# Two graph convolutions: 17 of 25 destination blocks as a dense product, the edges of the other nodes gathered by GpSimd and summed chunk by chunk

## The diff under test

The dense product is made for blocks 0 to 16 alone (nodes 0 to 8703), in both convolutions; the adjacency is still built and stored for all blocks. The edges of the other nodes, chunks 285 to 415 (131 chunks of 512 edges, four indirect DMAs of 128 rows for each), are gathered from `tab_h`, and in the second convolution from `tab_q`, into eight buffers. VectorE builds the selection matrix four chunks ahead (`match_far`, edges of dense nodes masked out), TensorE sums a chunk in four fp32 matmuls of 64 columns (`sum_far`), eight chunks among the matmuls of each dense block from the second on, and VectorE adds the two halves to `acc` (`add_far`). The node groups of the far nodes get a third place per block (`slot` 2); of the 49 groups four come after the last dense block. Own rows are loaded by ScalarE's queue instead of GpSimd's.

```diff
+JD = 17
+AHEAD = 4
+GATS = 8
+FAR = 1000000.0
...
-    JB = SG2 // 2
+    N0 = JD * BD
+    FIRST_FAR = JD * (BD // SN)
+    SLOTS = BD // SN + 1
+    C0 = CH * N0 // n_nodes - AHEAD
+    NGC = CH - C0
+    SLOT2_FROM = JD + 2 - (SG - FIRST_FAR)
+    NSEQ = SG
+    DENSE_TURNS = (NGC - 1) // RING
...
+        own_rows = [by_block(node_mem(first_, SB * D)) for first_ in (512, 640, 1728)]
+        far_sum = hT[0:D, 1, 0:SN]
...
+        gat_c, free_c = (zone[:, first_:first_ + width_] for first_, width_ in
+                         ((2 * AW + 2 * TL * D, GATS * TL * D), (free_at[0], AHEAD * TL * W)))
+        gat_c = gat_c.rearrange("p (s k c) -> p s k c", s=GATS, k=TL)
+        sel_c = free_c.rearrange("p (s k c) -> p s k c", s=AHEAD, k=TL)
+        masked = free_c[:, 0:NGC * TL]
+        rel_at = 2 * AW + 2 * TL * D + GATS * TL * D
+        rel_g = zone[:, rel_at:rel_at + NGC * TL // 2].bitcast(BF16)
...
+        def slots_of(i):
+            return [slot for slot in range(SLOTS)
+                    if (slot < 2 and 1 <= i <= JD) or (slot == 2 and SLOT2_FROM <= i <= JD + 1)]
+
+        def group_of(i, slot):
+
+            return i * 2 + (slot - 2) if slot < 2 else i + (FIRST_FAR - SLOT2_FROM)
+
+        def turn_of(i, slot):
+
+            if isinstance(i, int) and i < SLOT2_FROM:
+                return 2 * (i - 1) + slot
+            if isinstance(i, int) and i > JD:
+                return NSEQ - 1
+            return i * 3 + (2 * (SLOT2_FROM - 1) - 3 * SLOT2_FROM + slot)
...
+        def far_number(s_, i, u):
+
+            return i * RING + (s_ * NGC + u - RING)
+
+        def far_slot(s_, u, ring):
+            return (s_ * NGC + u) % ring
...
+        def chunks_in(i):
+            return 0 if isinstance(i, int) and i == 0 else NGC - (JD - 1) * RING if isinstance(i, int) and i == JD else RING
+
+        def far_at(s_, u):
+            return bank(2 + far_slot(s_, u, 2))[:, SN:SN + W]
+
+        def turned_at(slot):
+            return bank(slot)[:, 0:SB * D] if slot < 2 else bank(1)[:, SN:SN + SB * D]
+
+        def each_turn(eng, turn):
+
+            for i in range(SLOT2_FROM):
+                turn(i, i % 2)
+            with eng.Fori(0, (JD - 1 - SLOT2_FROM) // 2) as pairs_:
+                for n in range(2):
+                    turn(pairs_ * 2 + (SLOT2_FROM + n), n)
+            for i in range(JD - 1, JD + 2):
+                turn(i, i % 2)
...
-            def load_own(j):
-
-                pool.dma_start(own4, tab_h[bass.ds(j * BD, BD), :].rearrange("(k p) c -> p k c", p=P128)).then_inc(own_in, 16)
+            def gather_far(s_, table):
+
+                for k in range(NGC):
+                    number = s_ * NGC + k
+                    if number >= GATS:
+                        pool.wait_ge(far_summed, number - GATS + 1)
+                    for n in range(TL):
+                        nc.gpsimd.indirect_dma_start(
+                            out=gat_c[:, number % GATS, n, :], out_offset=None, in_=table,
+                            in_offset=bass.IndirectOffsetOnAxis(ap=src_i[:, (C0 + k) * TL + n:(C0 + k) * TL + n + 1], axis=0),
+                        ).then_inc(far_in[number % GATS], 16)
 
             gather_rest(0, tab_h)
-            with pool.Fori(0, JB) as j:
-                load_own(j)
-                wait_flow(pool, conv_of, "settled", 0, of_group(j, 1))
-                pool.sem_inc(pool_turn, 1)
-            pool.wait_ge(conv_of.sems["stored"], SG2 * conv_of.adds["stored"] + 16)
+            pool.wait_ge(split, XQ)
+            gather_far(0, tab_h)
+            pool.wait_ge(conv_of.sems["stored"], NSEQ * conv_of.adds["stored"] + 16)
             gather_rest(1, tab_q)
+            gather_far(1, tab_q)
...
+            ahead_of = late[:, 0:NGC - 3 * RING]
+            order(nc.vector.scalar_tensor_tensor(out=ahead_of, in0=base_n[:, 3 * RING:NGC],
+                                                 scalar=float(N0 - 2 * SN + (WAIT_TURNS - 1) * SN),
+                                                 in1=first_f[:, C0 + 3 * RING:CH], op0=ALU.add, op1=ALU.subtract))
+            order(nc.vector.tensor_reduce(out=flag[:, EARLY], in_=ahead_of, axis=AX.X, op=ALU.max))
+            order(nc.vector.scalar_tensor_tensor(out=flag[:, EARLY], in0=first_f[:, C0:C0 + 1], scalar=float(1 - N0),
+                                                 in1=flag[:, EARLY], op0=ALU.add, op1=ALU.max))
...
+            def match_far(s_, i, u):
+
+                number = far_number(s_, i, u)
+                k = i * RING + (u - RING)
+                if isinstance(k, int) and k >= NGC:
+                    k -= NGC
+                at_ = rel_g[:, k * TL:(k + 1) * TL] if isinstance(k, int) else rel_g[:, bass.ds(k * TL, TL)]
+                nc.vector.tensor_tensor(sel_c[:, far_slot(s_, u, AHEAD)], at_.unsqueeze(2).to_broadcast([P128, TL, W]),
+                                        iota_w[:, :].unsqueeze(1).to_broadcast([P128, TL, W]), ALU.is_equal) \
+                    .then_inc(far_matched, 1)
+
+            def add_far(s_, i, u, base):
+
+                number = far_number(s_, i, u)
+                dve.wait_ge(far_summed, number + 1)
+                if not isinstance(number, int):
+                    dve.sem_inc(dve_turn, 1)
+                into = acc[0:D, bass.ds(base, W)]
+                for n in range(2):
+                    if not isinstance(number, int) or 2 * number + n > 0:
+                        dve.wait_ge(far_added, number * 2 + n)
+                    nc.vector.tensor_tensor(into, into, far_at(s_, u)[n * D:(n + 1) * D, :], ALU.add).then_inc(far_added, 1)
+                if not isinstance(number, int) or number + AHEAD < 2 * NGC:
+                    match_far(s_, i, u + AHEAD)
+
+            def mask_far():
+
+                cols = rel[:, C0 * TL:CH * TL]
+                order(nc.vector.tensor_tensor(masked.rearrange("p (c k) -> p c k", k=TL), cols.rearrange("p (c k) -> p c k", k=TL),
+                                              base_f[:, C0:CH].unsqueeze(2).to_broadcast([P128, NGC, TL]), ALU.add))
+                order(nc.vector.tensor_scalar(masked, masked, float(N0), flag[:, IS_BAD2], ALU.is_lt, ALU.max))
+                order(nc.vector.scalar_tensor_tensor(out=rel_g, in0=masked, scalar=FAR, in1=cols, op0=ALU.mult, op1=ALU.add))
+                for u in range(AHEAD):
+                    match_far(0, 1, u)
...
-            def conv_block(j, even):
-                sum_block(0, j, even)
-                for half_ in range(2):
-                    hidden(j, half_)
-                    rows_q(j, half_)
-
-            def out_block(j, even):
-                sum_block(1, j, even)
-                for half_ in range(2):
-                    result(j, half_)
-
-            for s_, one_block in enumerate((conv_block, out_block)):
-                if s_ == 1:
-                    dve.wait_ge(sum_order, 6 * JB + 6)
-                rest_of_sums(s_, RC)
-                with dve.Fori(0, JB // 2) as i:
-                    for even in range(2):
-                        one_block(i * 2 + even, even)
-                if JB % 2:
-                    one_block(JB - 1, 0)
+            DONE = {0: [(lambda i: hidden(i, 0), 0), (lambda i: rows_q(i, 0), 2), (lambda i: hidden(i, 1), 3), (lambda i: rows_q(i, 1), 4),
+                        (lambda i: hidden(i, 2), 5), (lambda i: rows_q(i, 2), 7)],
+                    1: [(lambda i: result(i, 0), 0), (lambda i: result(i, 1), 1), (lambda i: result(i, 2), 4)]}
+
+            def conv_turn(s_):
+
+                def turn(i, even):
+                    if isinstance(i, int) and i == 0:
+                        return
+                    if not isinstance(i, int) or i <= JD:
+                        sum_block(s_, i - 1, 1 - even)
+                    chunks = chunks_in(i) if not isinstance(i, int) or i <= JD else 0
+                    bases = bases_of(mybir.EngineType.DVE, i * RING + (C0 - RING), chunks) if chunks else []
+                    slots = slots_of(i) if isinstance(i, int) else list(range(SLOTS))
+                    for u in range(RING):
+                        if u < chunks:
+                            add_far(s_, i, u, bases[u])
+                        for n, (piece, after_) in enumerate(DONE[s_]):
+                            if after_ == u and n * SLOTS // len(DONE[s_]) in slots:
+                                piece(i)
+                return turn
+
+            rest_of_sums(0, RC)
+            mask_far()
+            each_turn(dve, conv_turn(0))
+            dve.wait_ge(sum_order, 6 * JD + 6)
+            order(nc.vector.memset(acc[0:D, N0:NP], 0.0))
+            rest_of_sums(1, RC)
+            each_turn(dve, conv_turn(1))
...
+            def load_own(i, slot):
+                act.dma_start(own_rows[slot], tab_h[bass.ds(group_of(i, slot) * SN, SN), :].rearrange("(k p) c -> p k c", p=P128)) \
+                   .then_inc(own_in[slot], 16)
+
+            def take_far(s_, i, slot):
+
```

(187 more changed lines are left out.)

73 lines of the change are left out of this document (36 added, 37 removed).

## The computation

```python
def _L3_gnn_ref(x, edge_index, W1_l, b1, W1_r, W2_l, b2, W2_r):
    def _sage_conv(x, edge_index, W_l, b, W_r):
        src, dst = (edge_index[0], edge_index[1])
        msgs = x[src]
        agg = jax.ops.segment_sum(msgs, dst, num_segments=x.shape[0])
        cnt = jax.ops.segment_sum(jnp.ones((edge_index.shape[1],), x.dtype), dst, num_segments=x.shape[0])
        mean = agg / jnp.clip(cnt, 1.0)[:, None]
        return mean @ W_l + b + x @ W_r
    h = jax.nn.relu(_sage_conv(x, edge_index, W1_l, b1, W1_r))      # 64 -> 128
    return _sage_conv(h, edge_index, W2_l, b2, W2_r)                # 128 -> 64
...
h = jnp.maximum(_layernorm(x, axis=-1), 0.0)
x = x + _L0_gnn_ref(h, edge_index, edge_attr_64, ...)
h = jnp.maximum(_layernorm(x, axis=-1), 0.0)
x = x + _L1_gnn_ref(h, ..., src, dst, edge_type_8)
h = jnp.maximum(_layernorm(x, axis=-1), 0.0)
x = x + _L2_gnn_ref(h, src, dst, edge_attr_8, ...)
h = jnp.maximum(_layernorm(x, axis=-1), 0.0)
x = x + _L3_gnn_ref(h, edge_index, ...)
```

## The kernel as it stood

| | |
|---|---|
| median of 3 runs | 8276.61 us (8276.49 to 8277.53) |
| span of the profiled execution | 8279.9 us |
| mean granted TensorE clock | 0.895 of full speed |
| busy share of the span: TensorE, VectorE, ScalarE, GpSimd | 88%, 64%, 44%, 50% |
| first convolution (dense blocks) | to about 7380 us |
| second convolution | from 7412 us to the end |
| DMA, 7500 to 8250 us | 192 GB/s, 65% of the 16 engines' time |

### One profiled run, no edit

One profiled execution on the slowest core, in us unless ns is written; L12 is line 12 of the kernel. 1 busy time (PEld: TensorE's weight loads), 2 busy tenths in 40 slices (PEclk: granted clock), 3 DMA queues, 4 the chain that ended last, 5 costly groups with the idle time before them and its releaser, 6 DMA issues.

```text
span 8279.9 us, 178658 instructions
## 1 busy us (share of the span) xinstructions
PE 7285.9 (88%) x38368; PEld 3643.4 (44%) x38529; DVE 5307.0 (64%) x17475; ACT 3662.1 (44%) x6185; POOL 4143.2 (50%) x4668
## 2 busy tenths in 40 slices
PE   6999999957777777777679999999998999999999
PEld 5777777623333333333334444444443444444443
DVE  7888888857878888887757777777776111111111
ACT  5999999735555555555523333333332000000000
POOL 4333333267777777777667777777773000000000
PEclk9999999966767767666689999999999999999999
DMA  4333333433333333333222222222223555556665
GB/s 124 96 96 96 96 97 97 138 100 95 94 94 93 94 96 95 93 95 92 86 54 61 61 61 61 61 61 61 61 61 89 168 167 169 167 168 191 191 192 173
DMA packets 873402, 878.35 MB, mean 106 GB/s; under 512 B 219483, under 2 KB 694600, under 8 KB 873256
## 3 DMA queue, kind: packets, MB, share of 16 engines
q1 hardware_dynamic: 720119, 732.67, 28.1%
q0 software_dynamic: 115440, 129.86, 8.0%
q10 hardware_dynamic: 37760, 14.89, 0.7%
HBM read 650.07 MB, written 227.66 MB: 106 GB/s over the span
## 4 chain that ended last, share of the span: by engine, by line
PE 62%; DVE 13%; issue 11%; POOL 5%; ACT 3%; DMA 2%; DVEq 2%; SPq 1%; ACTq 0%; POOLq 0%; another core or an unknown queue 0%
PE ps L2346 13%; PE ps L2351 7%; PE ps L2223 6%; PE ps L2022 6%; POOL zone L954 5%; PE ps L2040 4%; PE ps L2047 4%; PE ps L2187 4%; PE ps L2215 3%; DVE zone L1567 2%; DVE zone L1284 2%; DVE zone L1569 2%; DMA zone<-tab_msg,idx 2%; PE ps L2242 2%; PE ps L2208 1%
## 5 line engine op out<-in xcount | busy, mean ns | idle before, releaser
L954 POOL DMA_INDIRECT zone<-tab_msg,idx x1664 | 1908.0, 1147 | 526.8 <-issue 455.0
L954 POOL DMA_INDIRECT zone<-tab_u,idx x1664 | 1594.8, 958 | 584.8 <-issue 482.0
L1889 ACT ACTIVATE zone<-ps 128x792 fp8e4<-128x792 f32 x1600 | 1257.5, 829 | 868.2 <-PE ps L2187 864.9
L2187 PE MATMUL ps<-zone 128*128 128x396 bf16 x3200 | 1111.3, 449 | 353.3 <-ACT zone L1889 190.9
L1284 DVE TENSOR_TENSOR zone<-ps,zone 128x512 f32<-128x512 f32 x1664 | 1063.8, 686 | 366.9 <-PE ps L2215 232.4
L2346 PE MATMUL ps<-zone 128*128 128x512 fp8e4 x4900 | 1154.2, 381 | 23.2 <-DMA zone<-adj 14.1
L2022 PE MATMUL ps<-zone 128*128 128x64 f32 (+1 forms) x6656 | 826.9, 279 | 240.1 <-DMA zone<-tab_msg,idx 236.2
L1569 DVE TENSOR_SCALAR zone<-tT,zone 128x392 bf16<-128x392 f16 x3200 | 1026.3, 321 | 0.0
L2223 PE MATMUL ps<-zone,w_bas 128*64 128x512 f32 x3328 | 899.4, 619 | 0.0
L2022 PEld LDWEIGHTS ps<-zone 128*128 128x128 f32 (+1 forms) x6656 | 728.6, 190 | 383.9 <-issue 364.1
L1567 DVE TENSOR_SCALAR zone<-tT,zone 128x128 bf16<-128x128 f16 x3200 | 807.4, 252 | 3.7 <-PE ps L2187 0.3
(11 more groups left out here) (306 smaller groups left out, 9762.7 us busy)
## 6 DMA issues: line engine op xcount, KB each, us to landing
zone<-adj SPq DMA_DIRECT2D x350, 768.0 KB, 4.6
adj<-zone SPq DMA_DIRECT2D x200, 784.0 KB
zone<-in_dst_row SPq DMA_DIRECT2D x832, 128.0 KB, 2.6
zone<-in_ea_T SPq DMA_DIRECT2D x416, 128.0 KB, 2.5
zone<-src_lin SPq DMA_DIRECT2D x3264, 0.5 KB
zone<-adj SPq DMA_DIRECT2D x50, 896.0 KB, 4.7
tab_msg<-zone SPq DMA_DIRECT2D x104, 256.0 KB, 2.1
zone<-tab_msg,idx POOLq DMA_INDIRECT x1664
```

The source lines that it names most:

```text
L954: nc.gpsimd.indirect_dma_start(out=gat(e, u)[:, k, :], out_offset=None, in_=table, in_offset=bass.IndirectOffsetOnAxis(ap=idx[:, u, k:k + ...
L1889: nc.scalar.activation(staging[m % 2][:, :, at_ * 2 * WN:(at_ + 1) * 2 * WN].rearrange("p b (w d) -> p w b d", w=2), pair_[:, :, 0:CX].rea ...
L2187: mm(bank(4 + w % 4)[:, 0:CX], hot_lo[w % HOTS], hot_hi[w % HOTS], start=True, stop=True) \
```

## Forecast, written ahead of the run

The prediction took TensorE to bound both convolutions: 8276.6 - 538 (dense blocks) + 197 (gathered chunks) + 27 (exposed node work) = 7963 us. It named 7970 us, range 7915 to 8050.

## Timing with the edit

The edit saved 4.4% of the run time.

| | before | after |
|---|---|---|
| median | 8277.07 us | 7909.77 us (4 runs, 7907.48 to 7911.44) |
| ratio | | 0.9556, 95% interval 0.9542 to 0.9569 |
| span of the profiled execution | 8279.9 us | 7909.9 us |
| first convolution, first dense matmul to last node product | 1046.8 us | 858.2 us |
| second convolution, first dense matmul to the end | 867.7 us | 686.1 us |

A forecast was written before the change was run, and what follows sets the result against it.

The forecast's parts named there:

- TensorE bounds the convolutions: Both convolutions: TensorE is busy nearly all the time and sets it; GpSimd, VectorE and ScalarE mostly wait for it.
- each removed dense block is worth its length: Both convolutions: 8 dense blocks fewer in each, at 33.6 us a block, take 538 us off TensorE's path.
- node work exposed at the two ends: Node groups after the last dense block: net +17 us in the first convolution, about +10 us in the second.
- A gathered chunk costs TensorE 0.75 us: Both convolutions: 131 chunks more in each, one seen at 0.63 us, taken as 0.75 us, add 197 us.
- GpSimd's 655 us of gathers hide under TensorE's 676 us in the second convolution: Second convolution: 524 gathers at 1.25 us nearly tie with TensorE's need; eight buffers should cover it.
- A gather beside the adjacency traffic may be slowed: Convolutions: beside 170 to 190 GB/s of adjacency loads a gather may cost more than the interaction stage's 1.25 us.
- The strongest way to slower: Both convolutions: gathers at 1.8 us or more make GpSimd the pace, about 8290 us; slower overall had 0.05.
- the tie: Second convolution: GpSimd's gathers at 655 us against TensorE's some 676 us, called nearly a tie.

## Review

### Why the prediction had the direction right and the amount wrong

The main cause of the outcome is the dense work taken from TensorE. With the work for the gathered chunks left out altogether and everything else of the change in place, the kernel took 7764.2 us, 514 us less than the kernel before; the chunks give 145.5 us of that back, and 7909.8 us results. Point by point:

- **TensorE bounds the convolutions, and each removed dense block is worth its length.** Right. The forecast took out 16 blocks at 33.6 us and gave back 27 us for node work exposed at the two ends, 511 us in all; without chunks 514 us were measured. By convolution it was 248 us where 252 were forecast, and 266 where 259 were, so the sum is closer than its parts. The node groups exposed behind the first convolution's dense blocks were also as forecast: four groups of about 12 us each, at the lower clock (granted 0.51 from 7168 to 7215 us), after two before.
- **A gathered chunk costs TensorE 0.75 us.** This is the step that failed, and it is nearly the whole miss. The 262 chunks were priced at 197 us and cost 145.5 us, 51 us less. (Another 7 us of the miss of 60 lie between the forecast's sum, 7963 us, and the 7970 us that were named.) In turns that TensorE paces, the difference with and without chunks is 0.42 us a chunk in the first convolution (48.58 - 45.20 us, eight chunks) and 0.49 us in the second (38.35 - 34.45 us). The price came from the one chunk that the kernel before already sums in this way (`sum_rest`, the pass over edges that the adjacency can't hold), whose eight records take 0.63 us, and was raised to 0.75 us without a row for the rest. But that chunk puts all four matmuls into the same 64 output partitions, as one sum, and the new code puts them alternately into the lower and the upper 64, as two sums. With the new code changed to one half and one sum, a chunk took 0.68 us instead of 0.45 us, and a turn 1.8 us more in both convolutions; that makes 0.65 us a chunk in the first ((50.40 - 45.20) / 8) and 0.71 us in the second ((40.16 - 34.45) / 8), so for that kind of chunk 0.75 us would have been only a little high. The row was of another kind of chunk than the one in the diff. Whether the placement alone makes the difference, or also that there are two sums, no run separates. The Trainium skill (TensorE: Matmul & The Clock Gate, section Part 3: Packing small matmuls — row/col tiling) says that small matmuls at different tile positions run concurrently in the same array, and that the start partition of the output is the column tile. The trace agrees with that, with 0.45 against 0.68 us for four fp32 matmuls of 64 columns. Their eight records start in four pairs in the first case, about 7 ns apart within a pair, and one by one in the second.
- **GpSimd's 655 us of gathers hide under TensorE's 676 us in the second convolution.** Wrong, as a consequence of the same term. The gathers cost what was forecast, 1.25 us each (1.257 in the mean). But with a cheap chunk TensorE needs only 38.35 us a turn, that is one dense block with its eight chunks, and not 40, less than the 40.2 us that GpSimd needs for the turn's 32 gathers. The head start of eight buffers is used up by about 7600 us; from there turns take 40 us, and the last two chunks are waited for 4.4 and 6.3 us. With these gathers left out, the turns stayed at 38.35 us and the second convolution took 666.6 us instead of 686.1. So GpSimd sets this stage's end, and 19.5 us of what the cheap chunks might have given were lost to it. With the pass over the rest left out of the second convolution, and so the first far gather started 14 us earlier, the kernel took 7897.5 us, 12.3 us less, which shows the same from the other side. And with the chunks in one half, so that a turn took 40.16 us as the forecast had it, TensorE waited for no gather: at that price the gathers would have been hidden.
- **A gather beside the adjacency traffic may be slowed.** It was not: 0.95 to 0.96 us at 160 to 200 GB/s as against 0.96 us in the interaction stage. Nor did the gathers slow the dense product: with the second convolution's gathers left out the DMA share fell from 0.67 to 0.59, and the turn stayed at 38.35 us; beside the gathers early turns took 38.1 to 38.4 us too. The strongest way to slower, 1.8 us a gather, had no support in what was measured.

Of the 145.5 us that the chunks cost, the traces put 59.7 us into the first convolution (16 turns at 3.4 us and some 6 us at its ends) and 84.0 us into the second: 62 us in TensorE's own turns, 14 us of turns paced by GpSimd, 8 us at the end. So the 51 us are the balance of two misses: the 256 chunks inside TensorE's turns cost it about 116 us where the price made 192, and nearly 30 us of waits and ends, which the forecast did not have, came back on top.

### What to carry to other kernels

When work is moved from a busy engine to another way of doing it, take the price of the new work from a row with the same placement, not only the same shape and count: the same four small matmuls took 0.45 us in alternate halves of the output partitions, as two sums, and 0.68 us in one half, as one sum. And when two engines come out nearly tied, work the sum for both ends of the price: here the cheaper price turned the tie around, the other engine's plain count (its start and 528 gathers at 1.26 us, four of them for the pass over the rest) set the end, and starting it earlier was worth almost as much as the head start: 12.3 us for 14.

### What was not expected of the hardware

- Four fp32 matmuls of 64 columns that go into alternate halves of the output partitions, two sums of two, take 0.45 us, with 0.38 us from their start to that of the next dense matmul; as one sum in one half they take 0.68 us. Set between dense matmuls, with three semaphore waits ahead of them, they leave no gap in the trace; a turn shows 0.42 to 0.49 us for each.
- GpSimd issued 524 gathers of 128 rows in a row at one every 1.26 us in the mean beside 190 to 200 GB/s of DMA traffic, with TensorE and VectorE at work, as evenly as in a stage with 61 GB/s.
